# Reciprocal roots as powers on GpSimd, expert weights loaded under the second attention, linear products taken sooner, and fewer masks before the maxima

## What was changed

Five things change. (1) The reciprocal root of every norm was Sqrt on ScalarE and a reciprocal on VectorE; now GpSimd adds the small constant and raises to the power -0.5. The front of layer 0 is reordered with it, and its loads move to other queues. (2) The loads of the experts' weights are issued by ScalarE, and those of the router by SyncE, before the attention of layer 1; three large transfers replace 24, into memory that the tables and columns of the front used. (3) The plan takes the linear products as soon as no maxima are left, unless the last event was a score. (4) In layer 1, only one of the two mask halves is added before the maxima, and where a chunk can hold visible keys for the upper 64 queries alone, the reduction covers those partitions, over maxima preset to a floor. (5) In layer 0 the second mask half covers the last 64 columns only.

```diff
@@ the plan
-            if others and (not first or len(at) == 0):
-                at["others"] = max(idle, clock.slot())
+            if others and not first:
+                at["others"] = max(idle, clock.unit_seen[-1])
...
             if "special" in now:
                 take = "special"
+            elif "others" in now and before != "scores":
+                take = "others"
@@ attention
+    def hidden_parts(i, kc):
+        return ((0, 0), (1, 64)) if not late_rows else (((0, 0),) if kc == OT * i else ((1, 0),))
+    def seen_rows(i, kc):
+        return slice(64, P) if late_rows and kc == OT * i + 1 else slice(0, P)
...
-                        for part in range(2):
+                        parts = hidden_parts(i, kc)
+                        for part, after in parts:
                             for half in range(2):
...
-                                hidden = late_columns(these, part, i, kc, w - masked)
+                                hidden = late_columns(these, part, i, kc, w - masked)[:, after:]
...
-                    dve.tensor_reduce(part_max[:, b, :, kc]...
+                    live = seen_rows(i, kc)
+                    dve.tensor_reduce(part_max[live, b, :, kc]...
...
+            if late_rows:
+                dve.memset(part_max[0:64], FLOOR).then_inc(floor_set, 1)
+                dve.wait_ge(floor_set, 1)
@@ ScalarE in attention
             if before:
                 before["scalar"](act)
+            if scalar_loads:
+                scalar_loads(act)
@@ norms (the same in all four places)
-        act.activation(self.root[:, y, tiles], self.var[:, y, tiles], ACT.Sqrt).then_inc(self.root_ready, 1)
+        pool.tensor_scalar(rstd, self.var[:, tiles] if y else self.mv[:, 0, tiles, 1], 1e-6 if y else 1e-5, None,
+                           ALU.add).then_inc(self.widened, 1)
+        pool.wait_ge(self.widened, step + 1)
+        pool.tensor_tensor(rstd, rstd, self.powers[:, 0:rstd.shape[1]], ALU.pow).then_inc(self.rstd_ready, 1)
...
-        self.then(dve, dve.reciprocal(self.rstd[:, y, tiles], self.root[:, y, tiles]))
@@ front of layer 0, VectorE
         statistics(0)
+        statistics(1)
         normalise(0)
-        statistics(1)
         normalise(1)
+        statistics(2)
+        statistics(3)
         subtract_high(dve, 0)
+        normalise(2)
+        subtract_middle(dve, 0)
         subtract_high(dve, 1)
-        subtract_middle(dve, 0)
+        normalise(3)
         subtract_middle(dve, 1)
         bounds_of_weights()
-        statistics(2)
-        subtract_high(dve, 2)
-        normalise(2)
...
@@ experts
-            for dst, src in small:
-                sp.dma_start(dst, src).then_inc(small_in, 16)
-            for e in range(E):
-                for dst, src in weights[e]:
-                    sp.dma_start(dst, src).then_inc(placed[e], 16)
...
+            pe.wait_ge(*weights_in)
             for e in range(E):
-                pe.wait_ge(placed[e], 48)
@@ build
+            def expert_loads(queue):
+                queue.dma_start(gates, a["wg"].rearrange("e p h -> p e h")).then_inc(experts_in, 16)
+                queue.dma_start(ups, a["wu"].rearrange("e p h -> p e h")).then_inc(experts_in, 16)
+                queue.dma_start(downs[:].rearrange("p e (c d) -> p (e c) d", c=HC),
+                                a["wd"].rearrange("e (c p) d -> p (e c) d", p=P)).then_inc(experts_in, 16)
```

More of the change, by code:

```diff
@@ L117, in layer0_front @@
     st, mv = core.sb("n0_st", [P, T, 6]), core.sb("n0_mv", [P, T, 2])
-    var, root, rstd = core.sb("n0_var", [P, T]), core.sb("n0_root", [P, T]), core.sb("n0_rstd", [P, T])
+    rstd = core.sb("n0_rstd", [P, T])
     sums = core.sb("f0_sums", [P, G + 1])
@@ L128, in layer0_front @@
         core.sem(f"l0_{n}") for n in ("first_landed", "w_landed", "landed", "ones_placed", "const_made", "ones_set"))
-    chain, var_ready, root_ready, tok_ready, transposed, cols_moved, biased = (
-        core.sem(f"n0_{n}") for n in ("chain", "var", "root", "tok", "transposed", "cols", "biased"))
+    chain, var_ready, rstd_ready, tok_ready, transposed, cols_moved, biased = (
+        core.sem(f"n0_{n}") for n in ("chain", "var", "rstd", "tok", "transposed", "cols", "biased"))
     bounds, tern_made, pool_chain, small, m1_moved = (
@@ L146, in tiles_of, with x_load @@
         return range(n * TC, (n + 1) * TC)
[L148 to L158, removed]
-    def sync(sp):
-        loads(sp, 0)
+    def x_load(queue, place):
+        queue.dma_start(*x_chunks[TOKENS[place]]).then_inc(x_landed[TOKENS[place]], 16)
+    def sync(sp):
+        x_load(sp, 0)
+        for dst, src in first_weights:
+            sp.dma_start(dst, src).then_inc(first_landed, 16)
+        x_load(sp, 2)
+        for dst, src in weights:
+            sp.dma_start(dst, src).then_inc(w_landed, 16)
+        for dst, src in others:
+            sp.dma_start(dst, src).then_inc(landed, 16)
         for half in range(2):
@@ L186, in scalar @@
     def scalar(act):
-        loads(act, 1)
+        x_load(act, 1)
+        x_load(act, 3)
         def parts_of(u):
@@ L218, in scalar @@
         parts_of(0)
+        columns(1)
+        middle_of(0)
         parts_of(1)
-        middle_of(0)
-        columns(1)
         middle_of(1)
[L223 to L232, removed]
+        for place in range(2, NC):
+            parts_of(place)
+            columns(place)
+            middle_of(place)
+        parts_of(NC)
+        middle_of(NC)
         for u in range(LATE, U):
@@ L237, in gpsimd @@
         ch = Chain(pool, const_made)
+        ch.then(pool.memset(c["powers"][:], -0.5))
         ch.then(pool.memset(ident[:], 0.0))
@@ L243, in gpsimd @@
                                    base=0, pattern=[[-1, P]], channel_multiplier=1))
+        for place, n in enumerate(TOKENS):
+            pool.wait_ge(var_ready, place + 1)
+            spread = rstd[:, n * TC:(n + 1) * TC]
+            ch.then(pool.tensor_scalar(spread, mv[:, n * TC:(n + 1) * TC, 1], 1e-5, None, ALU.add))
+            pool.tensor_tensor(spread, spread, c["powers"][:, 0:TC], ALU.pow).then_inc(rstd_ready, 1)
         pool.memset(values[:, :, :, D:D + 1], 1.0).then_inc(ones_set, 1)
@@ L292, in statistics @@
             for t in tiles_of(n):
-                last = dve.bn_aggr(mv[:, t, :], st[:, t, :])
-            ch.then(last)
-            dve.tensor_scalar(var[:, n * TC:(n + 1) * TC], mv[:, n * TC:(n + 1) * TC, 1], 1e-5, None, ALU.add).then_inc(var_ready, 1)
+                ins = dve.bn_aggr(mv[:, t, :], st[:, t, :])
+            ins.then_inc(var_ready, 1)
         def normalise(place):
             n = TOKENS[place]
-            dve.wait_ge(root_ready, place + 1)
-            ch.then(dve.reciprocal(rstd[:, n * TC:(n + 1) * TC], root[:, n * TC:(n + 1) * TC]))
+            dve.wait_ge(rstd_ready, place + 1)
             for t in tiles_of(n):
@@ L361, in tensor @@
     def tensor(pe):
-        pe.wait_ge(const_made, 2)
+        pe.wait_ge(const_made, 3)
         def transposes(place):
@@ L682, in attention @@
 def attention(nc, core, ps, tag, plan, c, qs, ks, values, masks, wo, base, out, q_staged, k_staged, probs, probs_free=(),
-              more_loads=None, before=None, base_ready=None, network=None, others=None, aside=None, between=None):
+              more_loads=None, scalar_loads=None, before=None, base_ready=None, network=None, others=None, aside=None, between=None):
     W, TQ, HB, SB = plan.W, plan.TQ, plan.HB, plan.SB
@@ L914, in _ @@
                 before["scalar"](act)
-            for i, (kind, e) in enumerate(events):
-                if i == aside_at:
-                    aside_scalar(act)
+            if scalar_loads:
+                scalar_loads(act)
+            for kind, e in events:
                 if kind == "scores":
@@ L962, in clear @@
                                    pattern=[[0, 2], [0, 2], [1, masked]], channel_multiplier=-1).then_inc(cleared, 1)
-            for kind, n in events:
+            for i, (kind, n) in enumerate(events):
+                if i == aside_at:
+                    aside_pool(pool)
                 if kind == "scores" and n % SB == SB - 1 and n // SB in diagonal:
@@ L1072, with __init__ @@
     ALL = T + OT
-    def __init__(self, core, x, x_own):
-        self.x, self.x_own = x, x_own
+    def __init__(self, core, x, x_own, powers):
+        self.x, self.x_own, self.powers = x, x_own, powers
         self.xn, self.hid, self.g1 = core.sb("xn1", [P, T, P]), core.sb("hid", [P, T, P]), core.sb("g1", [P, P])
@@ L1078, in __init__ @@
         self.st, self.mv = core.sb("n1_st", [P, self.ALL, 6]), core.sb("n1_mv", [P, 2, self.ALL, 2])
-        self.var, self.root, self.rstd = (core.sb(f"n1_{n}", [P, 2, self.ALL]) for n in ("var", "root", "rstd"))
+        self.var, self.rstd = core.sb("n1_var", [P, self.ALL]), core.sb("n1_rstd", [P, 2, self.ALL])
         self.square = core.sb("n1_square", [P, TC])
-        self.g1_in, self.chain, self.var_ready, self.root_ready, self.xn_ready, self.hid_ready = (
```

(50 more changed lines are left out.)

103 lines of the change are left out of this document (47 added, 56 removed).

## The program it belongs to

```python
# layer 0, x is (1, 2048, 128); layernorm divides by sqrt(var + 1e-5)
xn = layernorm(x)
a = causal_softmax_attention(xn @ Wqkv + bqkv) @ Wout + bout        # 16 heads of 8
h = bitlinear(xn, w_fc) + gate * (xn @ v.T @ fast_b.T @ u.T)        # ternary weights, 128 -> 512
x = x + a + bitlinear(maximum(h, 0) ** 2, w_proj)                   # 512 -> 128
# layer 1; rmsnorm divides by sqrt(mean square + 1e-6)
xn = layernorm(x)
lin = linear_attention(xn)          # relu(rope(q)), relu(rope(k)); sums over ALL keys of k x (v, 1); @ Wo
hid = xn + causal_softmax_attention(rope(rmsnorm(xn) * g1)) @ wo
y = rmsnorm(hid) * g2
logits = y @ w_router               # 8 experts, the best 2 of each token, softmax over the two
moe = sum over experts e of combine[t, e] * ((silu(y @ wg[e]) * (y @ wu[e])) @ wd[e])   # 128 -> 384 -> 128
out = x + lin + hid + moe
```

## Where the time went without the edit

| | us |
|---|---|
| kernel, median of 3 runs (lowest, highest) | 711.47 (711.37, 713.13) |
| profiled execution: its own time | 712.41 |
| its span on the slowest core (all cores 696.5 to 710.7) | 710.7 |
| PE busy | 619.0 (87%) |
| DVE busy | 513.0 (72%) |
| ACT busy | 412.9 (58%) |
| POOL busy | 104.1 (15%) |
| DVE maxima, line 994: 336 reductions | 379.3, mean 1171 ns |
| PE masks of layer 0, line 810: 384 products | 40.4, mean 241 ns |
| PE masks before the maxima of layer 1, line 810: 128 products | 25.4, mean 471 ns |
| PE busy in 110 to 300 us | 184.77 of 190 |
| DVE busy in 20 to 40 us | 11.99 of 20 |

### Profiler output for the unedited kernel

The page is one execution under the profiler, slowest core; times in us unless marked ns, Lnnn a source line. Parts: engine busy times, 40 slices in busy tenths (PEclk is TensorE's granted clock), DMA queues, the critical chain, the costliest instruction groups (busy, mean ns, idle before and its releaser), DMA issues. The chain is left out here.

```text
span 710.7 us, 12832 instructions; the slowest of 8 cores (696.5 to 710.7 us)
## 1 busy us (share of the span) xinstructions
PE 619.0 (87%) x5042; PEld 272.7 (38%) x5042; DVE 513.0 (72%) x803; ACT 412.9 (58%) x931; POOL 104.1 (15%) x136
## 2 busy tenths in 40 slices
PE   2368987999999999999999999989796699998398
PEld 1132442232323233332333334532664135546287
DVE  3557878989899988899868888662595678820254
ACT  1330215878787877888868778575244136663142
POOL 0660421010101010100101111223233000000000
PEclk9765979999999999999989999976998669975699
DMA  4776650000000000000000000000359400000440
GB/s 124 195 163 134 130 122 1 1 2 1 1 1 2 1 1 1 3 1 1 2 1 2 3 1 2 3 0 1 118 137 251 108 1 2 3 2 1 122 149 8
DMA packets 38179, 32.10 MB, mean 45 GB/s; under 512 B 7492, under 2 KB 37332, under 8 KB 37860
## 3 DMA queue, kind: packets, MB, share of 16 engines
q1 hardware_dynamic: 36312, 30.36, 17.5%
q10 hardware_dynamic: 1808, 0.93, 0.5%
HBM read 21.17 MB, written 9.96 MB: 44 GB/s over the span
## 5 line engine op out<-in xcount | busy, mean ns | idle before, releaser
L994 DVE TENSOR_REDUCE a_part_max<-psum 128x2 f32<-128x1024 f32 (+2 forms) x336 | 379.3, 1171 | 52.3 <-PE psum L810 34.0
L929 ACT ACTIVATE a_probs<-psum 128x512 f32<-128x512 f32 (+8 forms) x768 | 335.2, 520 | 125.3 <-PE psum L858 74.1
L880 PE MATMUL psum<-a_probs,values 128*9 128x512 f32 (+15 forms) x1792 | 183.6, 487 | 0.4 <-ACT a_ctx_rows L950 0.2
L858 PE MATMUL psum<-qs,ks 50*128 50x512 bf16 (+3 forms) x640 | 166.6, 360 | 9.7 <-ACT a_probs L929 7.4
L801 PE MATMUL psum<-ks,qs 48*128 48x512 bf16 (+3 forms) x640 | 136.9, 362 | 10.1 <-DVE a_part_max L994 5.6
L858 PEld LDWEIGHTS psum<-qs,ks 50*128 50x128 bf16 x640 | 46.0, 94 | 162.6 <-ACT a_probs L929 144.9
L961 POOL TENSOR_SCALAR_AFFINE_SELECT a_probs<-a_probs 128x512 f32<-128x512 f32 x64 | 41.1, 642 | 338.0 <-ACT a_probs L929 337.9
L801 PEld LDWEIGHTS psum<-ks,qs 48*128 48x128 bf16 x640 | 36.2, 95 | 54.0 <-DVE a_part_max L994 32.3
L880 PEld LDWEIGHTS psum<-a_probs,values 128*9 128x9 f32 x1792 | 27.4, 89 | 53.2 <-issue 37.3
L810 PE MATMUL psum<-future,rows 64*128 64x128 bf16 (+1 forms) x384 | 40.4, 241 | 0.0
L1023 DVE RECIPROCAL a_rden<-psum 128x16 f32<-128x16 f32 (+1 forms) x20 | 4.9, 246 | 45.9 <-PE psum L821 45.7
(11 more groups left out here) (205 smaller groups left out, 557.8 us busy)
## 6 DMA issues: line engine op xcount, KB each, us to landing
ks<-parts SPq DMA_DIRECT2D x16, 384.0 KB, 7.4
parts<-a_probs SPq DMA_DIRECT2D x8, 384.0 KB, 3.4
qs<-parts SPq DMA_DIRECT2D x8, 384.0 KB, 6.7
parts<-a_probs SPq DMA_DIRECT2D x8, 256.0 KB, 3.7
tables<-in_tables SPq DMA_DIRECT2D x1, 2048.0 KB, 9.5
parts<-parts SPq DMA_DIRECT2D x4, 384.0 KB, 4.2
moe_raw<-in_wg SPq DMA_DIRECT2D x8, 192.0 KB, 4.7
moe_raw<-in_wu SPq DMA_DIRECT2D x8, 192.0 KB, 4.9
```

The lines of the kernel that those rows point to most:

```text
L858: ins = pe.matmul(bank[:, m, skip:W], ks[rows(half, True), 2 * j + pr, t * P:(t + 1) * P], qs[rows(half, True), cq, 2 * j + pr, skip:W], s ...
L880: ins = pe.matmul(ps[32 * g:32 * g + D + 1, O0, skip:W], values[:, t, HQ * j + g, :], probs[:, k % RING, g % 2, g // 2, skip:W], start=(t ...
L929: act.activation(probs[:, k % RING, half, prs[0]:prs[-1] + 1, skip:W], ps[:, bank_of(b), :].rearrange("p (h q) -> p h q", h=HB)[:, :, skip:W],
L994: dve.tensor_reduce(part_max[:, b, :, kc].rearrange("p (h m i) -> p h m i", h=2, m=2)[:, :, prs[0]:prs[-1] + 1, i], ps[:, bank:bank + 2, 0 ...
```

## Timing with the edit

Change in run time: -3.5%.

The changed kernel took 688.45 us (median of 4 runs, 683.99 to 708.48), where the kernel before took 712.3 us beside it (711.37 to 724.88). The ratio is 0.9649, with a 95% interval of 0.9579 to 0.9718. The profiled execution took 687.06 us and spans 685.2 us on its slowest core, against 710.7 before.

The account below looks back on a forecast made before the run. TensorE was taken to set the pace in layer 1's attention, with VectorE's reductions the next limit. Gains of 8 + 5 + 3.5 + 3 + 1 + 1 = 21.5 us gave 690 us, between 680 and 701.

Parts of the forecast that it names:

- The front of layer 0: Layer 0's front: VectorE idles 8 of 20 us behind short serial steps; the reordering should give 3 us.
- The linear products: Layer 1's attention: products follow the last maxima, still cost TensorE time, but their waits for VectorE vanish: 5 us saved.
- The masks before the maxima of layer 1: Layer 1's attention: half of 25.4 us of masks go, VectorE's reductions limit next: 8 us of the stage's 60 saved.
- The front of layer 1: Layer 1's front: a gain of 1 us.
- The case against: Lower clock for 20 us more of maxima, early weights delaying keys 5 us, powers costing fronts 5: 714 us; slower 0.03.
- The head of the experts: Experts' chain: the router's load holds VectorE 5.29 us; without it, root still made on GpSimd, 3.5 us saved.
- The expert weights: Experts: the loads of the weights themselves hold nothing for long; no size was given.
- The narrower masks of layer 0: Layer 0: 192 of 384 products of 241 ns lose half their columns, running two by two: 1 us gained.

## Review

### Why the prediction held in its sum and failed in its terms

The prediction was 690 us in 680 to 701, and the kernel took 688.45. The sum came out because terms that were too small and terms that were too large cancelled, which is luck and not a property of the working: the front of layer 0 and the linear products gave some 20 us more than forecast, and the masks and the front of layer 1 some 14 to 18 us less. The main cause of the measured gain is the reordered front of layer 0: with the old front put back alone the kernel took 706.55 us, 16.7 us worse by the ratios. The second is the linear products taken early: with the old rule for them it took 703.18 us against 689.96 on the same chip.

**The front of layer 0, predicted 3 us, measured 15.4.** This is the step that failed most. It was sized by VectorE's idle time in one stretch, 8 of 20 us, as if the gain were bounded by a share. The front is a chain: load, statistics, root, transposes, projection, split, DRAM and back, and four chunks pass through it. What counts is when the last chunk enters it. Its transposes began at 36.6 us and begin at 17.4 us, because the statistics of all four chunks now run before the splits; the first score product follows at 35.3 us instead of 53.8 on the slowest core. Some 1.7 us of the gain are the load queues': ScalarE no longer issues loads before its first work, and from the first statistics to the first normalising step 3.0 us pass instead of 4.7. The powers themselves are not the reason: with Sqrt and the reciprocal kept in the new order and with the new load queues, the first score product came at 37.2 us (median of the cores) against 36.5 with the powers and 51.9 before. A part of the old front was a collision: VectorE's subtraction of 0.69 us took 4.48 us, from 43.93 to 48.41 us, while GpSimd added a bias over all of x from 43.35 to 47.86 us, and ScalarE waited 6.29 us for that split before it could take up the last projections. On two cores where the addition met a later subtraction the first score product came at 48.4 and 49.0 us instead of 50.5 to 53.8, so this part is worth an estimated 3.5 us. The Trainium skill's "SBUF — State Buffer", section "Who interferes with whom", says that a VectorE instruction with two SBUF inputs contends with a GpSimd instruction that reads SBUF, and that the port pair they share is an exclusive lock. The trace agrees: the subtraction ends 0.55 us after the addition, about its own length later. In the new order the addition runs from 40.80 to 45.30 us, beside steps of VectorE that read PSUM, and the subtraction behind it takes 0.68 us.

**The linear products, predicted 5 us, measured 13.** The prediction had it that beside the scores they still cost TensorE time and that only the waits of their short steps vanish. Both hold: with the products last, 15.4 us lie between the attention's output and the first transpose of the experts, of which the sums are 5.9, and with them early 4.4, so that 5.1 us of short steps and waits went; and the early sums lengthen the stretch from the last product for maxima to the first score of the last job from 7.0 to 9.8 us, as TensorE was idle for only 0.6 us of it. What was left out is the clock behind them, which makes the sums cost less than they did at the end and speeds up what follows: the last job's scores and values take 14.0 us at a granted clock of 1.0 on seven of eight cores, where with the products last they take 17.4, for the most part at 0.5. So the part up to the attention's output did not grow (28.2 us with the products in it, 29.2 without), and the whole 11 us at the end were gained.

**The masks before the maxima of layer 1, predicted 8 us, measured 1.3 us in their stretch and at most 5 in all.** The number of mask products halved, from 128 to 64, but their time fell from 25.4 to 16.4 us and not to 12.7, as products that follow each other overlap: four take 1.06 us on the slowest core and two 0.63. And a TensorE that is busy all the time and a VectorE at 4.33 of 5 us do not mean that VectorE's idle time can be had: TensorE still has the scores of the job before to do in between, in a fixed order, and what holds the two engines apart there was not tried. With both halves back alone the kernel took 693.32 us, 4 to 5 us more by the ratios, with intervals that overlap, and the stretch of maxima beside scores grew by only 1.3 us.

**The front of layer 1, predicted 1 us of gain, measured 10 us of loss** by the medians of the stretches up to the first scores of its attention. Early weights were named only in the case against, with 5 us, and they are most of it. The 4.7 MB are issued by ScalarE when its front is done, and the last chunk of keys is still to go to DRAM and back: the two steps moved from 6.0 to 16.6 us apart on the slowest core, and from 6.1 to 9.5 by the median of the cores. With the loads held until the keys had landed, they were 6.2 us apart again, 7 us of that stretch came back and the kernel took 684.51 us, some 6 us less by the ratios, with intervals that overlap. Some 3 us of the loss stay unexplained. TensorE was at the lower clock level for 31.9 us among the maxima there, against 20.5 in the kernel before, and what that costs is not known. In the Trainium skill's "DMA: Bandwidth & Descriptors", section "Queues, rings and completion order", the queues of SyncE and ScalarE are rings on the same 16 DMA engines, each of which takes turns between them packet by packet. The runs agree: another queue did not keep the transfers apart.

**The head of the experts, predicted 3.5 us, measured 2.3 by the median of the cores** and 3.6 on the slowest, where the load had held VectorE longest. The router's load left the path, and the power took some of it back: an addition of 0.22 us and the power of 0.71 us on GpSimd are now in the chain. The expert weights held nothing before, as was said: the stretch of the products took 36.0 us before and 35.3 to 37.9 after.

**The narrower masks of layer 0, predicted 1 us.** The stretch lost 5.0 us in one profile and 2.6 in the next of the same code, and in the five others with the narrower masks 0.1 to 2.4. The size is open.

**The case against, 714 us.** It put the maxima of layer 1 at the lower clock level for 20 us more, and most of that came: between the first and the last product that feeds them TensorE was granted 0.5 for 36.2 us instead of 20.5 (medians of the cores), and for 36.9 in a second profile. This stretch grew from 68.3 to 73.5 and 74.5 us, with the late keys in it; what the clock cost there was not tried apart. The 714 us do not follow from the terms: on 690 us, 20 us of clock, 5 of keys and 5 of powers give 720, or 710 if 20 us at the lower level cost half of their length.

### What to carry to other kernels

A front that pipelines chunks is sized by when the last chunk enters the chain and by which short steps of later chunks stand behind long ones of earlier chunks in an engine's order; the idle share of an engine there says little. Independent products that stand last, with short serial steps behind each, are worth taking earlier even where TensorE has no gap for them: here they cost 2.8 us among the scores and took 11 us off the end, and the clock of the work behind them gave 3.4 us back. What they do to the clock has to be read from the granted clock of each core. Loads that are moved early were not free here while a round trip through DRAM was still to be made; holding them back by one wait took 7 us off the stretch and, by ratios whose intervals overlap, some 6 us off the kernel.

### What the runs showed of the hardware that was not expected

Behind the last maxima TensorE was busy for 4.8 to 5.0 of each 5 us at a granted clock of 0.50 (1.2 GHz) when only scores, values and small transposes ran there (with the products last, 625 to 640 us; in the 5 us before, in which the clock fell, it was busy for 4.30). It was busy for 4.55 to 5.0 of each 5 us at 1.0 (2.4 GHz) when the 32 fp32 products of the linear sums, 3.8 us, came first (the changed kernel, 620 to 635 us). That held on seven of eight cores; on the eighth the clock fell in spite of the sums. The busy share does not tell the level; only the granted clock does.

One large addition on GpSimd, 4.51 us over 128 x 2048 values in SBUF, stretched a VectorE subtraction with two SBUF inputs from 0.69 to 4.48 us, in the kernel before and again with the old front put back (4.47 us). The changed kernel has a small case of its own: in the experts' norm two VectorE products of the hidden state with its weights take 0.99 us together instead of 0.61, while GpSimd adds two tiles of 128 x 256 values for 0.72 us beside them.

A power of 128 x 4 values on GpSimd takes 1.04 us, and with the addition ahead of it 1.36 us. The addition, Sqrt on ScalarE (0.21 us), the reciprocal on VectorE (0.18 us) and the handovers between them took 0.62 us for the second chunk of the kernel before. So the powers made each chain longer, and why the front still came out some 0.7 us shorter with them was not traced to a step. The changed kernel still loads a table for 1.28 us ahead of its first chunk, at 1.91 us, where nothing waits for it; over the whole kernel ScalarE loads 4 tables instead of 10.
